# Cross-attention with scores in a ring of three bank pairs, Exp in halves, and one bank each for the output and the projections

### What does this kernel compute?

```python
b, s, hid = x.shape                      # 16, 56, 128; 16 heads of width 8
q = (Q @ Wq.T + bq).reshape(B, Sq, N_HEADS, HEAD_DIM).transpose(0, 2, 1, 3)
k = (K @ Wk.T + bk).reshape(B, Sk, N_HEADS, HEAD_DIM).transpose(0, 2, 1, 3)   # Sk = 1500
v = (V @ Wv.T + bv).reshape(B, Sk, N_HEADS, HEAD_DIM).transpose(0, 2, 1, 3)
scores = jnp.einsum('bhqd,bhkd->bhqk', q, k) / jnp.sqrt(jnp.asarray(HEAD_DIM, q.dtype))
scores = scores + mask                   # the mask is all zeros
attn = jax.nn.softmax(scores, axis=-1)
out = jnp.einsum('bhqk,bhkd->bhqd', attn, v)
return out.transpose(0, 2, 1, 3).reshape(B, Sq, D_MODEL) @ Wo.T + bo
```

### What does the change do?

- The scores of half a unit (two groups of heads) take one pair of banks, and the halves go round three pairs, banks 0 to 5. Exp takes a unit in two instructions of half the size. The scores of the next unit wait for the first of them, the product for both.
- The outputs of all batches collect in bank 6. TensorE waits, at the head of each batch, for the copy of the batch just before.
- All projections go through bank 7, so each waits for the copy of the one before. Each is issued as four column tiles of 32.
- The sum of terms uses bank 7 too, in four column tiles, and stands between the scores and the product of the fifth unit. The second value projection waits for the shift.
- At the end, the two gathering products of the last batch use bank 7 in turn, and the second waits for the reciprocal of the first. At the start, the sum of terms and the turn of the second part of the self-attention output are reordered around the first scores.

```diff
--- before.py
+++ after.py
@@ -55,6 +55,7 @@
 GW = HPG * S
 UT = 2
 NU = KT // UT
+OUT_BANK, PROJ_BANK = 6, 7
 
 HEADROOM = 50.0
 GUARD = 54.0
@@ -563,6 +564,19 @@
                 nc.vector.tensor_scalar(att[:, self.cols], att[:, self.cols], bias[:, BV2:BV2 + 1], None,
                                         ALU.add).then_inc(self.att_ready, 1)
 
+            def take_in_turn(self, dve, bank):
+
+                dve.wait_ge(self.summed, 1)
+                inv = xt[:, self.cols]
+                nc.vector.reciprocal(inv, ps[:, bank, 0:self.n]).then_inc(self.inv_ready, 1)
+                dve.wait_ge(self.inv_ready, 1)
+                dve.wait_ge(self.summed, 2)
+                nc.vector.tensor_tensor(att[:, self.cols], ps[:, bank, 0:self.n], inv, ALU.mult)\
+                         .then_inc(self.num_ready, 1)
+                dve.wait_ge(self.num_ready, 1)
+                nc.vector.tensor_scalar(att[:, self.cols], att[:, self.cols], bias[:, BV2:BV2 + 1], None,
+                                        ALU.add).then_inc(self.att_ready, 1)
+
         class Norm:
 
             def __init__(self, tag, y, target, stack):
@@ -643,15 +657,20 @@
             q_own = [sx(f"q_own_{u}", [P, HPG, S]) for u in range(2)]
 
             def k_matmul(u, n, bank):
-                return nc.tensor.matmul(ps[:, bank, 0:KC], wts[:, WK2, :], ctx_buf[u][:, n * KC:(n + 1) * KC],
-                                        start=True, stop=True)
+                for g in range(GROUPS):
+                    rows_ = slice(32 * g, 32 * g + 32)
+                    last = nc.tensor.matmul(ps[rows_, bank, 0:KC], wts[:, WK2, rows_],
+                                            ctx_buf[u][:, n * KC:(n + 1) * KC], start=True, stop=True)
+                return last
 
             def v_matmul(u, n, bank):
                 for i in range(4):
                     t = 4 * n + i
-                    last = nc.tensor.matmul(ps[0:KW, bank, i * P:(i + 1) * P],
-                                            ctx_buf[u][:, t * KW:(t + 1) * KW], wts[:, WV2, :],
-                                            start=True, stop=True)
+                    for g in range(GROUPS):
+                        z = min(32 * g + 32, KW)
+                        last = nc.tensor.matmul(ps[32 * g:z, bank, i * P:(i + 1) * P],
+                                                ctx_buf[u][:, t * KW + 32 * g:t * KW + z], wts[:, WV2, :],
+                                                start=True, stop=True)
                 return last
 
             def k_evacuate(u, n, bank):
@@ -704,6 +723,7 @@
                 out_free = sem("out_bank_free")
 
                 FULL = 9
+                Q_BANK = (0, PROJ_BANK)
 
                 def batches(eng, body):
 
@@ -714,6 +734,10 @@
                             body(2 * i + u, u)
                     for b in range(B - 2, B):
                         body(b, b % 2)
+
+                def score_bank(n):
+
+                    return 2 * (n % 3)
 
                 def there(b):
                     return not isinstance(b, int) or b < B
@@ -767,8 +791,9 @@
                                 t = UT * j + i
                                 for g in range(GROUPS):
                                     rows_ = slice(32 * g, 32 * g + 32)
+                                    bank = score_bank(2 * j + g // 2) + g % 2
                                     last = nc.tensor.matmul(
-                                        ps[0:KW, g, i * GW:(i + 1) * GW], k_t[u][rows_, t * KW:(t + 1) * KW],
+                                        ps[0:KW, bank, i * GW:(i + 1) * GW], k_t[u][rows_, t * KW:(t + 1) * KW],
                                         q_own[u][rows_, :, :].rearrange("p h s -> p (h s)"), start=True, stop=True)
                             last.then_inc(scores_done, 1)
 
@@ -780,15 +805,22 @@
                                     h, w, at = (HPG * g, 3 * S, 0) if n < GROUPS else (HPG * g + 3, S, 3 * S)
 
                                     last = nc.tensor.matmul(
-                                        ps[32 * g:32 * g + 32, 4 + u, at:at + w],
+                                        ps[32 * g:32 * g + 32, OUT_BANK, at:at + w],
                                         values[u][0:KW, t, VC * h:VC * h + 32],
                                         probs[j % 2][0:KW, g, i * GW + at:i * GW + at + w],
                                         start=(t == 0 and n < GROUPS), stop=(t == KT - 1), skip_group_check=True)
                             last.then_inc(probs_free, 1)
 
-                        def unit(multiply, u, n, m, bank):
-                            pe.wait_ge(bank_read, m + 1)
-                            multiply(u, n, bank).then_inc(proj_done, 1)
+                        def unit(multiply, u, n, m):
+                            if not isinstance(m, int) or m > 0:
+                                pe.wait_ge(bank_read, m)
+                            multiply(u, n, PROJ_BANK).then_inc(proj_done, 1)
+
+                        def sum_terms():
+                            for g in range(GROUPS):
+                                last = nc.tensor.matmul(ps[32 * g:32 * g + 32, PROJ_BANK, 0:H], ones[:, 0:32], terms[:, :],
+                                                        start=True, stop=True)
+                            last.then_inc(bound_done, 1)
 
                         def early_v(n):
                             v_matmul(0, n, 5 + n).then_inc(early_done, 1)
@@ -798,7 +830,7 @@
                         def project_q(part):
                             a, z = PARTS_OF_X[part]
                             pe.wait_ge(first.xt_ready, part + 1)
-                            nc.tensor.matmul(ps[:, 5 * part, 0:(z - a) * P], wts[:, WQ2, :], xt[:, a * P:z * P],
+                            nc.tensor.matmul(ps[:, Q_BANK[part], 0:(z - a) * P], wts[:, WQ2, :], xt[:, a * P:z * P],
                                              start=True, stop=True).then_inc(q_projected, 1)
 
                         for part in range(2):
@@ -808,17 +840,16 @@
                         pe.wait_ge(k0_ready, 1)
                         first.turn(pe, 0, 2)
                         project_q(0)
-                        pe.wait_ge(k0_ready, NKC)
+                        pe.wait_ge(v0_ready, NKC)
                         pe.wait_ge(terms_ready, 1)
-                        nc.tensor.matmul(ps[:, 4, 256:256 + H], ones[:, :], terms[:, :],
-                                         start=True, stop=True).then_inc(bound_done, 1)
-                        pe.wait_ge(v0_ready, 1)
-                        first.turn(pe, 1, 5)
+                        sum_terms()
                         pe.wait_ge(first.y_ready, 2)
-                        pe.wait_ge(first.xt_ready, 1)
                         pe.wait_ge(q_ready, 1)
                         pe.wait_ge(q_own_ready, 1)
+                        pe.wait_ge(k0_ready, NKC)
                         scores(0, 0)
+                        pe.wait_ge(shift_ready, 1)
+                        first.turn(pe, 1, PROJ_BANK)
                         project_q(1)
 
                         def body(b, u):
@@ -826,41 +857,47 @@
                                 if j == 0:
                                     if isinstance(b, int) and b == 0:
                                         pe.wait_ge(v0_ready, NKC)
-                                    pe.wait_ge(out_free, b + 1)
+                                    if not isinstance(b, int) or b > 0:
+                                        pe.wait_ge(out_free, b)
                                 if not isinstance(b, int) or b > 0:
                                     if j % 2 == 0:
                                         pe.wait_ge(v_ready, 3 * (b - 1) + j // 2 + 1)
-                                pe.wait_ge(exp_done, NU * b + j + 1)
+                                pe.wait_ge(exp_done, 2 * (NU * b + j) + 1)
                                 if j + 1 < NU:
                                     scores(u, j + 1)
                                 elif there(b + 1):
                                     pe.wait_ge(k_ready, 3 * b + 3)
                                     pe.wait_ge(q_own_ready, b + 2)
                                     scores(1 - u, 0)
+                                if there(b + 1) and j == 4:
+                                    pe.wait_ge(bank_read, 6 * b + 4)
+                                    pe.wait_ge(terms_ready, b + 2)
+                                    sum_terms()
+                                pe.wait_ge(exp_done, 2 * (NU * b + j) + 2)
                                 product(u, j)
                                 if there(b + 1):
                                     if j == 0:
+                                        if isinstance(b, int) and b == 0:
+                                            pe.wait_ge(q_ready, 2)
                                         pe.wait_ge(ctx_in[1 - u], 8 * b + 16 + 8 * u)
                                     if j < 3:
```

(57 more changed lines are left out.)

### What did one profiled run look like?

How to read it: one execution, slowest core, us unless ns; L and a number is a source line. 1 busy time by engine, 2 the same in 40 slices (tenths; PEclk the granted TensorE clock), 3 DMA queues, 4 the chain that set the end, 5 groups by cost and what they waited for, 6 DMA issues and landing times. The chain is left out here.

```text
span 509.5 us, 14632 instructions
## 1 busy us (share of the span) xinstructions
PE 458.3 (90%) x6387; PEld 344.5 (68%) x6387; DVE 213.2 (42%) x461; ACT 253.8 (50%) x232; POOL 68.1 (13%) x75
## 2 busy tenths in 40 slices
PE   4488768999999999989999999999948999999994
PEld 1165544767776776766777677677535798999994
DVE  2799753442443344243244334424216652111214
ACT  1043545555555555566555555555332933454451
POOL 0977000000000000000000000020012201311100
PEclk9799998999999999999999999999987999999998
DMA  8300001011101101101110110100300001211101
GB/s 247 111 1 2 0 1 62 3 62 63 40 26 60 60 0 60 61 19 41 60 41 20 60 60 0 60 2 23 104 7 0 2 1 46 79 42 42 41 2 36
DMA packets 6918, 21.02 MB, mean 41 GB/s; under 512 B 1001, under 2 KB 3314, under 8 KB 6882
## 3 DMA queue, kind: packets, MB, share of 16 engines
q1 hardware_dynamic: 6882, 20.51, 12.6%
HBM read 20.05 MB, written 0.46 MB: 40 GB/s over the span
## 5 line engine op out<-in xcount | busy, mean ns | idle before, releaser
L887 ACT ACTIVATE probs<-ps,shift 125x1792 f32<-125x1792 f32 x96 | 168.4, 1754 | 121.9 <-PE ps L770 98.9
L770 PE MATMUL ps<-q_own,k_t 32*125 32x224 f32 x1536 | 100.4, 375 | 7.2 <-ACT probs L887 7.1
L770 PEld LDWEIGHTS ps<-q_own,k_t 32*125 32x125 f32 x1536 | 67.0, 183 | 48.7 <-ACT probs L887 38.9
L782 PEld LDWEIGHTS ps<-probs,values 125*32 125x32 f32 x3072 | 74.5, 109 | 32.2 <-issue 26.7
L782 PE MATMUL ps<-probs,values 125*32 125x168 f32 (+1 forms) x3072 | 93.5, 262 | 0.6 <-ACT probs L887 0.6
L658 DVE TENSOR_SCALAR k_t<-ps,bias 128x500 f32<-128x500 f32 x45 | 33.2, 739 | 90.6 <-PE ps L646 90.6
L1423 ACT ACTIVATE hid<-ps,b 128x512 f32<-128x512 f32 (+1 forms) x72 | 43.0, 635 | 47.9 <-PE ps L1340 47.8
L1358 PE MATMUL ps<-contexts_or_experts,hid 128*128 128x128 f32 x504 | 59.3, 275 | 2.2 <-DVE acc L1522 1.8
L1358 PEld LDWEIGHTS ps<-contexts_or_experts,hid 128*128 128x128 f32 x504 | 58.4, 192 | 3.1 <-issue 2.0
L662 DVE COPY values<-ps 125x512 f32<-125x512 f32 x45 | 31.1, 690 | 61.1 <-PE ps L652 61.0
L652 PE MATMUL ps<-wts,contexts_or_experts 128*125 128x128 f32 x384 | 54.0, 284 | 0.0
(11 more groups left out here) (127 smaller groups left out, 302.0 us busy)
## 6 DMA issues: line engine op xcount, KB each, us to landing
contexts_or_experts<-in_ctx_t SPq DMA_DIRECT2D x16, 750.0 KB, 4.2
contexts_or_experts<-in_experts SPq DMA_DIRECT2D x9, 512.0 KB, 3.6
const<-in_constants SPq DMA_DIRECT2D x1, 738.0 KB, 5.7
mask_rows<-in_mask SPq DMA_DIRECT2D x1, 656.2 KB, 10.1
xt<-in_x_t SPq DMA_DIRECT2D x2, 224.0 KB, 3.1
xn<-in_x SPq DMA_DIRECT2D x1, 448.0 KB, 8.3
wts<-in_w_t SPq DMA_DIRECT2D x1, 384.0 KB, 4.8
out<-xn SPq DMA_DIRECT2D x1, 256.0 KB, 2.3
```

Of the source, the lines that this page charges most:

```text
L770: last = nc.tensor.matmul(ps[0:KW, g, i * GW:(i + 1) * GW], k_t[u][rows_, t * KW:(t + 1) * KW], q_own[u][rows_, :, :].rearrange("p h s -> ...
L782: last = nc.tensor.matmul(ps[32 * g:32 * g + 32, 4 + u, at:at + w], values[u][0:KW, t, VC * h:VC * h + 32], probs[j % 2][0:KW, g, i * GW + ...
L887: nc.scalar.activation(probs[j % 2][0:KW, :, :], ps[0:KW, 0:GROUPS, 0:UT * GW], ACT.Exp, bias=shift[u][0:KW, 0:1]).then_inc(exp_done, 1)
```

### What were the times without the change?

| what | value |
| --- | --- |
| time, median of 3 runs | 513.67 us (513.14 to 514.26) |
| the profiled execution's own time | 511.3 us |
| span of the trace | 509.5 us |
| TensorE matmul busy | 458.3 us (90%) |
| TensorE weight load busy | 344.5 us (68%) |
| ScalarE busy | 253.8 us (50%) |
| VectorE busy | 213.2 us (42%) |
| Exp of cross-attention, L887 | x96, 168.4 us, 1754 ns each |
| mean granted TensorE clock | 0.976 |

### What was predicted before the run?

Prediction: ScalarE's loop and a nearly full TensorE bound the unit; afterwards TensorE's order does, plus the output-bank wait. Batches add 15 us, the last gives about 1 back: 514 + 14, near 527.5 us, range 517 to 540; slower 0.85.

### Faster or slower?

Run time went up by 5.7%.

The changed kernel takes 543.38 us (median of 4 runs, 541.71 to 544.55), the kernel before 513.96 in the same comparison: 1.0572 times as long, with a 95% interval of 1.0534 to 1.061. It is slower, as forecast, but by 29.4 us and not by 14, and 543.38 lies above the range of 517 to 540. The profiled execution took 541.71 us, its span is 539.9 us, and the mean granted clock of TensorE 0.943 (0.976 before).

The account below looks back on a forecast made before the run.

Parts of the forecast that it names:

- Two limits coincide: Cross-attention unit: the loop through ScalarE lasts 2.91 us, and TensorE is about full as well.
- the ring takes ScalarE's loop off the path, and TensorE's order sets the unit: Cross-attention: ring and halves of Exp take the 2.91 us ScalarE loop off the path; TensorE's order stays.
- A unit of 2.81 us: Cross-attention: a unit becomes about 2.81 us instead of 2.91 to 3.23.
- the tiles 0.1 us: Column tiles: perhaps 0.1 us goes where the array changed form between product and projection; the projection runs about as now.
- The single output bank makes the scores at the head of each batch wait 1.7 to 2.0 us: Batch head: TensorE stands until the output copy ends, 1.7 us per batch, up to 2.0 where the loop turns.
- A batch of 19.0 us, 15 times 1.0 more: Batch: 16.9 + 0.3 + 1.8 = 19.0 us, 1.0 more than before; 15 times that is +15 us.
- 16.9 + 0.3 = 17.2: Batch without the bank wait: six units of 2.81 us are 16.9; the sum of terms with its wait adds 0.3.
- up to 2.0 where the loop turns: Batch heads at loop turns: the wait for the output bank is up to 2.0 us instead of 1.7.

### Why was the forecast right in direction and half the size?

**The main cause of what it missed is that TensorE's loop no longer stayed on the engine.** Projections in four column tiles raised one turn of the loop (two batches) from 1280 matmul and weight load records to 1664. Between 160 and 330 us of the span the kernel before moved no block on the queue that the profile calls instruction, the changed one 38. At each of the five turns TensorE stood 2.95 to 3.5 us instead of 1.84 at an ordinary boundary, and units behind such a stand ran at half clock, one of them 5.04 us instead of 2.71. With the loop written out and nothing else altered, the kernel took 522.0 us instead of 543.4: 21.4 us, or some 20 if each is put against the kernel before of its own comparison. The kernel before slowed from 510.95 to 519.44 us when nothing but its loop was lengthened, to 2560 records, and showed the same transfers, stands of 2.3 us where it had stood 0.2, and half clock behind one of its two turns. With the projections back on the full array, and so 1304 records in a turn, the transfers and the long stands were gone.

The slowdown as a whole is the wait for the single output bank (23.8 us), which was forecast, and the loop (21.4 us), which was not, less what the shorter units gave (14.7 us). That is 30.5 us against 29.4 measured; the difference is that of the kernel before between the two comparisons, 513.96 and 512.85 us.

The Trainium skill, "Runtime: NRT & Kernel Launch", section "Instruction fetch mechanics", says that a taken branch whose target is not in the window at hand forces a fetch of that page before execution goes on. The stands of 2.95 to 3.5 us agree: the profile shows nothing that released them ("issue"). The same section describes the memory as a FIFO refilled in blocks of 16 KiB, with purely sequential prefetch. The blocks of about 16 KB agree; loops of 1280 and 1304 records turned with no transfer or with one in 170 us, so here instructions already fetched were used again, which that section does not describe.

Point by point:

- *Two limits coincide; the ring takes ScalarE's loop off the path, and TensorE's order sets the unit.* Right. Units went from 2.91 to 2.71 us, and ScalarE's 1.91 us for two halves fitted beside TensorE's work.
- *A unit of 2.81 us.* Slightly too long. The forecast gave the tiles 0.1 us; they gave 0.11 between product and projection (0.90 to 0.79) and 0.09 in the projection (1.04 to 0.95). With the projections back on the full array, and all else as changed, 0.90 and 1.04 were back. The Trainium skill, "TensorEngine Tiling (Array Packing)", section "Key Properties", says that a change of tiling mode drains TensorE. The 0.79 against 0.90 agrees, since product and projection now have the same form of tile; that the drain is what went is not shown by itself.
- *The single output bank makes the scores at the head of each batch wait 1.7 to 2.0 us.* Right: 1.35 to 2.1 us at the ten boundaries where the loop does not turn, ended by the output copy. With outputs and projections exchanging two banks so that this wait goes, and the loop written out in both, the time fell from 522.0 to 498.2 us: 23.8 us, where the forecast had 15 x 1.8 = 27.
- *A batch of 19.0 us, 15 times 1.0 more.* The undisturbed batches took 17.9 to 18.9 us, so this sum was good, if a little high; with both the wait and the loop taken out they took 16.6 to 17.0 us but for one, where the forecast without the wait is 16.9 + 0.3 = 17.2. **The step that failed is the one from such a batch to fifteen of them**: it let a turn of the loop cost only 0.3 us more of waiting ("up to 2.0 where the loop turns"), though the diff turned 2 and 8 matmul records of a projection into 8 and 32, and it had no term for the granted clock. In place of 0.3 us, the five turns cost some 20 us together, about 4 us each. The kernel without the loop, at 522.0 us, lies near the forecast of 527.5 and within its range.
- *Sum, by medians.* 512.85 (the kernel before, in the comparison that the variants were run in) - 14.7 (shorter units, last batch and start together, left when both waits are taken out) + 23.8 (output bank) + 21.4 (loop) = 543.4 us. This sum closes by construction, since each term is a difference of two measured times. At the turns, loading and copy wait overlap, so the shares depend on the order in which they are taken out: with the loop kept, removing the copy wait gave only 12.2 us.

The start took some of the gain: in the traces the first key projection of the loop's work came at 88.73 us instead of 85.18, 1.1 of which was there before the change acts, and the first Exp at 84.28 instead of 81.41, since it now stands behind a turned copy that waits for the first scores and the shift. The kernel with the loop written out has the same start, and there the two came at 87.08 and 82.77, so part of this is a difference between executions.

Of the some 20 us the longer standing itself is the smaller part. In the traces, the stands at the five turns sum to 16.0 us and those at the same five batch heads of the written-out kernel to 9.8, which is 6.2 us. The five batches behind the turns, from head to head, took 20.3 to 21.1 us, where four of the same five took 18.4 in the written-out kernel and the fifth, behind a fallen clock, 20.0; against 18.4 that is 12.4 us together: half clock and a few short further stands.

What stays open is why the clock fell where it did, and so how much of this the loading owns. With projections on the full array there was no loading, and yet the clock halved behind seven of fifteen boundaries, in the later part at every second one, behind stands of 1.8 us; that kernel took 549.7 us, so putting the records back did not bring the time down. In the changed kernel the clock fell behind all five turns and one other boundary, with the loop written out behind two of fifteen. That loading lengthens the stand, and that the time goes down when it goes by writing the loop out, is shown; which stands cost the clock is not.

### What carries over to other kernels?

When an edit splits instructions inside a loop, count the records of one turn of the loop on that engine, and look in the profile whether its instruction queue moves anything while the loop runs: a quiet queue before and a busy one after is a cost of its own, paid at every turn. A bank that is freed at a batch's end and wanted at once by the next batch costs the whole chain of copies between; letting two uses exchange banks gave 23.8 us here with no bank more. And a stand of TensorE is to be priced with what comes behind it, since here, at one turn, 1.4 us more of standing went with 2.3 us more in the unit after it.

### What did the runs show of the hardware that was not expected?

- A TensorE loop of 1280 or 1304 matmul and weight load records ran with at most one instruction transfer between 160 and 330 us; with 1664 or 2560 there were 38 and 26 in the same stretch, each of about 16 KB, and the turn back cost a stand of 2.3 to 3.5 us. Straight code streamed without such a stand: the written-out kernel moved 29 blocks there, all its stands ended with the output copy, and its batches took 17.9 to 18.6 us, but for two at whose head the clock had fallen.
- The granted clock fell to half behind stands of 1.8 us in one kernel (projections on the full array) and stayed at 1.00 behind thirteen of fifteen stands of 1.35 to 2.0 us in another (the loop written out).
- A projection in four tiles of 32 columns took no longer than one of 128 columns (0.95 against 1.04 us for 500 columns moved), and a product in the same form of tile ahead of it took 0.79 us instead of 0.90 up to its start.
